# For nine of 32 scan steps TensorE forms u times B from u turned and a diagonal of B

**Profile.** How to read it: one execution, slowest core, us unless ns; L and a number is a source line. 1 busy time by engine, 2 the same in 40 slices (tenths; PEclk the granted TensorE clock), 3 DMA queues, 4 the chain that set the end, 5 groups by cost and what they waited for, 6 DMA issues and landing times. The chain is left out here.

```text
span 242.7 us, 3635 instructions; the slowest of 8 cores (241.3 to 242.7 us)
## 1 busy us (share of the span) xinstructions
PE 198.9 (82%) x1222; PEld 131.0 (54%) x1222; DVE 183.3 (76%) x431; ACT 116.2 (48%) x221; POOL 89.3 (37%) x134
## 2 busy tenths in 40 slices
PE   6589999875476596797999997899894999998981
PEld 6468576322122252342566564757693999974640
DVE  2257599999999989999869797748999529376542
ACT  8114699993668213522157532478730124323340
POOL 6134017754446426465784111202397000102111
PEclk9659999999957589999999999999977699999997
DMA  4879384310202030200000000000021210000000
GB/s 109 246 169 297 129 233 135 114 75 16 86 0 86 3 86 1 86 0 0 0 3 0 1 0 3 1 0 3 5 27 18 22 22 0 5 0 0 3 22 22
DMA packets 18588, 12.31 MB, mean 51 GB/s; under 512 B 11910, under 2 KB 17034, under 8 KB 18570
## 3 DMA queue, kind: packets, MB, share of 16 engines
q1 hardware_dynamic: 18570, 12.08, 18.2%
HBM read 11.25 MB, written 0.29 MB: 48 GB/s over the span
## 5 line engine op out<-in xcount | busy, mean ns | idle before, releaser
L913 POOL TENSOR_TENSOR shared_region<-shared_region,m_c_sb 128x512 f32<-128x512 f32 x31 | 39.3, 1266 | 18.6 <-DVE shared_region L1367 18.4
L1036 PE MATMUL m_yps<-shared_region,ident 128*128 128x512 f32 x64 | 37.6, 673 | 5.3 <-DVE m_g L1377 3.5
L1212 ACT ACTIVATE shared_region<-m_delta,m_a_neg 128x256 f32<-128x256 f32 x64 | 27.6, 496 | 13.7 <-DVE shared_region L1367 11.2
L1036 PEld LDWEIGHTS m_yps<-shared_region,ident 128*128 128x128 f32 x64 | 13.6, 218 | 10.4 <-issue 4.9
L1026 PE MATMUL m_Bps<-m_bc,m_sel 96*128 96x512 bf16 x22 | 9.3, 428 | 9.7 <-DVE shared_region L1367 9.7
L656 DVE SCALAR_TENSOR_TENSOR f_acc<-f_s,f_gate,f_acc 128x256 f32<-128x256 f32 x30 | 14.7, 491 | 3.1 <-ACT f_s L532 2.0
L1367 DVE TENSOR_TENSOR_SCAN shared_region<-shared_region,m_carry,m_Bps 128x256 f32<-128x256 f32 x22 | 15.8, 740 | 0.9
L1356 DVE TENSOR_TENSOR m_Bps<-m_u,m_Bps 128x512 f32<-128x512 f32 x22 | 14.9, 677 | 0.0
L1367 DVE TENSOR_TENSOR_SCAN shared_region<-shared_region,m_Bps 128x256 f32<-128x256 f32 x22 | 14.1, 674 | 0.8
L479 PE MATMUL m_front<-f_parts,f_zh 128*128 128x512 f16 x48 | 14.3, 379 | 0.4 <-ACT f_s L532 0.4
L909 POOL COPY m_carry<-shared_region 128x2 f32<-128x2 f32 x16 | 3.0, 185 | 30.1 <-DVE shared_region L1367 30.1
(11 more groups left out here) (404 smaller groups left out, 509.2 us busy)
## 6 DMA issues: line engine op xcount, KB each, us to landing
m_c_sb<-m_c_rows SPq DMA_DIRECT2D x8, 512.0 KB, 4.2
split_whole<-in_L_ffn_expert_w SPq DMA_DIRECT2D x8, 256.0 KB, 7.5
s_w_in<-in_L_attn_b_W_in SPq DMA_DIRECT2D x2, 656.0 KB, 7.6
m_w_conv<-in_L_attn_a_conv_w SPq DMA_DIRECT2D x1, 1024.0 KB, 9.3
x_res<-in_L_attn_a_x SPq DMA_DIRECT2D x2, 256.0 KB, 7.2
m_w_in<-in_L_attn_a_in_proj_w SPq DMA_DIRECT2D x1, 512.0 KB, 6.7
s_w_out<-in_L_attn_b_W_out SPq DMA_DIRECT2D x1, 512.0 KB, 8.8
shared_region<-s_y SPq DMA_DIRECT2D x32, 16.0 KB, 1.9
```

Source lines behind the costliest of these rows:

```text
L913: nc.gpsimd.tensor_tensor(hc[:, step % NHC], hs[:, step % NHS], bc_mid(c_sb[:, quad % 2, n % NCQ, :], KD), ALU.mult).then_inc(s_hc, 1)
L1036: nc.tensor.matmul(yps[:].rearrange("p k t -> p (k t)"), ident[:], hc[:, step % NHC].rearrange("p k t -> p (k t)"), start=(n == 0), stop=( ...
L1212: ins = nc.scalar.activation(dA[:, step % NDA, m, :], delta[:, h, m, :], ACT.Exp, scale=a_neg[:, m, n:n + 1])
```

**Timings so far.**

| | us |
|---|---|
| time, median of 3 runs (244.38 to 245.25) | 244.84 |
| profiled execution, its own time | 244.76 |
| span of the profiled execution, slowest core | 242.7 |
| TensorE busy (matmul) | 198.9 |
| VectorE busy | 183.3 |
| ScalarE busy | 116.2 |
| GpSimd busy | 89.3 |

**Computes.**

```python
delta = softplus(delta @ dt_proj_w.T + dt_proj_b)
deltaA = exp(delta[..., None] * A)
BX = (delta * xc)[..., None] * Bm[:, :, None, :]
_, hs = associative_scan(_scan_combine, (deltaA, BX), axis=1)
y = einsum('blhn,bln->blh', hs, Cm) + D * xc
out = y * silu(z) @ out_proj_w.T
```

**Patch.** For the steps 8, 10, 12, 14 of the first half and 3, 5, 7, 9, 11 of the second, u times B is made by TensorE. With the tokens on the partitions, the product is a matmul of u turned (tokens x channels) with a diagonal matrix of B's values of that state. So for each half TensorE turns B and C (`turn_b`) and u (`turn_u`), ScalarE copies both from PSUM (`take_b`, `take_u`), and for each such step ScalarE makes two diagonals of 128 x 128 (`diagonal`) and TensorE runs four float32 products, two for each block of channels (`inject` of TensorE), instead of the broadcast. VectorE leaves out its product in these steps. B and u turned share the PSUM bank `spare`. The third of four `split.high` pieces of ScalarE moves from the second half into the first; the two semaphores of ident and of the padding become one.

```diff
-    HT, XC, CV, Z, DBC, DT = range(6)
+    HT, XC, CV, Z, DBC, DT, BT, UT = range(8)
     WARM_UP = 10
+    BY_PE = (8, 10, 12, 14, NS + 3, NS + 5, NS + 7, NS + 9, NS + 11)
...
+        b_turned = sb("b_turned", [P, 2, TB, 2 * NS])
...
+        u_turned = (g[:].rearrange("p k t -> p (k t)"), y2[:].rearrange("p k t -> p (k t)"))
+        b_diag = hT[:].rearrange("p i (k t) -> p i k t", k=TB)
+
+        def dve_injects(step):
+
+            return sum(s not in BY_PE for s in range(step + 1))
+
+        B_TURNED, U_TURNED, DIAGONAL = range(3)
+        operands = [(B_TURNED, 0), (U_TURNED, 0), (DIAGONAL, 8), (DIAGONAL, 10), (DIAGONAL, 12), (B_TURNED, 1), (DIAGONAL, 14),
+                    (U_TURNED, 1)] + [(DIAGONAL, step) for step in BY_PE if step >= NS]
+
+        def operand(kind, of):
+            return operands.index((kind, of)) + 1
...
-        order = [(0, HT), (0, XC), (1, HT), (0, CV), (0, DBC), (0, Z), (0, DT), (1, XC), (1, CV), (1, Z), (1, DBC), (1, DT)]
+                        CV: turn_bank[:], Z: front[1][:], DBC: front[0][:], DT: front[1][:],
+                        BT: spare[:], UT: spare[:]})
+        order = [(0, HT), (0, XC), (1, HT), (0, CV), (0, DBC), (0, Z), (0, DT), (0, BT), (1, XC), (0, UT), (1, CV), (1, Z),
+                 (1, DBC), (1, BT), (1, DT), (1, UT)]
...
+            def turn_b(h):
+
+                pe.wait_ge(s_dlow, h + 1)
+                if h == 1:
+                    pe.wait_ge(s_inj, operand(U_TURNED, 0))
+                for t in range(TB):
+                    mm = nc.tensor.matmul(bank_of(h, BT)[:, 2 * NS * t:2 * NS * (t + 1)], dlow[R:R + 2 * NS, t * P:(t + 1) * P],
+                                          ident[R:R + 2 * NS, R:R + 2 * NS], start=(t == 0), stop=(t == TB - 1),
+                                          skip_group_check=True)
+                mm.then_inc(s_full, 1)
+
+            def turn_u(h):
+
+                pe.wait_ge(s_u, h + 1)
+                pe.wait_ge(s_inj, operand(B_TURNED, h))
+                for t in range(TB):
+                    for k in range(KD):
+                        mm = nc.tensor.transpose(bank_of(h, UT)[:, t * D + k * P:t * D + (k + 1) * P],
+                                                 u[:, h, k, t * P:(t + 1) * P], ident[:])
+                mm.then_inc(s_full, 1)
+
+            def inject(step):
+
+                h, n = divmod(step, NS)
+                wait_if(pe, s_scan, step - len(bx) + 1)
+                pe.wait_ge(s_inj, operand(DIAGONAL, step))
+                bank = bx[step % len(bx)]
+                for t in range(TB):
+                    for k in range(KD):
+                        mm = nc.tensor.matmul(bank[:, k, t * P:(t + 1) * P], u_turned[h][:, t * D + k * P:t * D + (k + 1) * P],
+                                              b_diag[:, BY_PE.index(step) % 2, t, :], start=(t == 0 and k == 0),
+                                              stop=(t == TB - 1 and k == KD - 1), skip_group_check=True)
+                mm.then_inc(s_B, 1)
...
-                    broadcast_B(step + 2)
+                    if step + 2 in BY_PE:
+                        inject(step + 2)
+                    else:
+                        broadcast_B(step + 2)
...
+            turn_b(0)
...
-            front_pieces = {0: lambda: convs(1, 3, 5), 1: lambda: convs(1, 5, 7), 2: lambda: convs(1, 7, 8),
+            front_pieces = {0: lambda: (convs(1, 3, 5), turn_u(0)), 1: lambda: convs(1, 5, 7), 2: lambda: convs(1, 7, 8),
                             3: lambda: (in_proj(1, Z, KD, 0), in_proj(1, Z, KD, 1)), 4: lambda: add_up(),
-                            6: lambda: x_proj(1), 8: lambda: dt_proj(1), 10: lambda: accumulate_skip(0)}
+                            6: lambda: x_proj(1), 8: lambda: (turn_b(1), dt_proj(1)), 10: lambda: accumulate_skip(0),
+                            15: lambda: turn_u(1)}
...
+            def take_b(h):
+                act.wait_ge(s_full, full(h, BT))
+                nc.scalar.activation(b_turned[:, h], bank_of(h, BT)[:, 0:TB * 2 * NS].rearrange("p (t n) -> p t n", t=TB),
+                                     ACT.Copy).then_inc(s_inj, 1)
+
+            def take_u(h):
+                act.wait_ge(s_full, full(h, UT))
+                nc.scalar.activation(u_turned[h], bank_of(h, UT), ACT.Copy).then_inc(s_inj, 1)
+
+            def diagonal(step):
+
+                h, n = divmod(step, NS)
+                at = BY_PE.index(step)
+                act.wait_ge(s_inj, operand(B_TURNED, h))
+                if at >= 2:
+                    act.wait_ge(s_B, BY_PE[at - 2] + 1)
+                for t in range(TB):
+                    ins = nc.scalar.activation(b_diag[:, at % 2, t, :], ident[:], ACT.Copy, scale=b_turned[:, h, t, n:n + 1])
+                ins.then_inc(s_inj, 1)
...
-            pieces = {0: lambda: split.square(act, 0), 1: lambda: split.square(act, 1), 2: lambda: split.square(act, 2),
-                      3: lambda: split.square(act, 3), 4: lambda: (take_conv(1), take_z(1)), 7: lambda: take_dlow(1),
-                      9: lambda: split.high(act, 0), 10: lambda: split.high(act, 1), 11: lambda: softplus(1)}
+            pieces = {0: lambda: split.square(act, 0), 1: lambda: (split.square(act, 1), take_b(0)),
+                      2: lambda: split.square(act, 2), 3: lambda: (split.square(act, 3), take_u(0), diagonal(8)),
+                      4: lambda: (take_conv(1), take_z(1)), 6: lambda: diagonal(10), 7: lambda: take_dlow(1),
+                      8: lambda: diagonal(12), 9: lambda: (take_b(1), split.high(act, 0)),
+                      10: lambda: (diagonal(14), split.high(act, 1)), 11: lambda: (split.high(act, 2), softplus(1))}
...
-            pieces = {0: lambda: split.high(act, 2), 1: lambda: split.high(act, 3), 2: lambda: ssd.rates(act),
-                      7: lambda: ffn.take_zT(act, 0), 10: lambda: ffn.take_zT(act, 1), 12: lambda: (ffn.tanh(act, 0), ffn.silu(act, 0, 0), ffn.silu(act, 0, 1)),
+            pieces = {0: lambda: (take_u(1), diagonal(NS + 3)), 1: lambda: (split.high(act, 3), diagonal(NS + 5)),
+                      2: lambda: ssd.rates(act), 3: lambda: diagonal(NS + 7), 5: lambda: diagonal(NS + 9),
+                      7: lambda: (diagonal(NS + 11), ffn.take_zT(act, 0)), 10: lambda: ffn.take_zT(act, 1), 12: lambda: (ffn.tanh(act, 0), ffn.silu(act, 0, 0), ffn.silu(act, 0, 1)),
...
+                if step in BY_PE:
+                    return
...
-                dve.wait_ge(s_bx, step + 1)
+                dve.wait_ge(*(s_B, step + 1) if step in BY_PE else (s_bx, dve_injects(step)))
```

More of the change, by code:

```diff
@@ L761, in phase_mamba_ffn @@
         s_pool = sem("pool_step")
-        s_id = sem("ident_ready")
-        s_pad = sem("conv_pad_ready")
+        s_id = sem("ident_and_conv_pad_ready")
         s_sel = sem("selectors_ready")
@@ L790, in phase_mamba_ffn @@
         s_bx = sem("bx_ready")
+        s_inj = sem("inject_operands_ready")
         s_dA = sem("dA_ready")
@@ L813, in phase_mamba_ffn @@
         bias.whole = g[0:bias.E + 2]
+        u_turned = (g[:].rearrange("p k t -> p (k t)"), y2[:].rearrange("p k t -> p (k t)"))
[7 more added lines that the diff above has]
+            return operands.index((kind, of)) + 1
         front_banks = ({HT: front[0][:], XC: front[1][:], CV: front[0][:], Z: yps[:].rearrange("p k t -> p (k t)"),
-                        DBC: front[0][:], DT: front[1][:]},
+                        DBC: front[0][:], DT: front[1][:],
+                        BT: spare[:], UT: spare[:]},
                        {HT: Bps[:, 1].rearrange("p i t -> p (i t)"), XC: mix_bank[:],
-                        CV: turn_bank[:], Z: front[1][:], DBC: front[0][:], DT: front[1][:]})
-        order = [(0, HT), (0, XC), (1, HT), (0, CV), (0, DBC), (0, Z), (0, DT), (1, XC), (1, CV), (1, Z), (1, DBC), (1, DT)]
+                        CV: turn_bank[:], Z: front[1][:], DBC: front[0][:], DT: front[1][:],
+                        BT: spare[:], UT: spare[:]})
+        order = [(0, HT), (0, XC), (1, HT), (0, CV), (0, DBC), (0, Z), (0, DT), (0, BT), (1, XC), (0, UT), (1, CV), (1, Z),
+                 (1, DBC), (1, BT), (1, DT), (1, UT)]
         def bank_of(h, use):
@@ L884, in _ @@
                                     pattern=[[-1, P]], channel_multiplier=1).then_inc(s_id, 1)
-            nc.gpsimd.memset(xc[:, :, 0:CT - 1], 0.0).then_inc(s_pad, 1)
+            nc.gpsimd.memset(xc[:, :, 0:CT - 1], 0.0).then_inc(s_id, 1)
             primer.constants()
@@ L982, in conv @@
                 if h == 0 and m == 0 and j == 0:
-                    pe.wait_ge(s_pad, 1)
+                    pe.wait_ge(s_id, 2)
                     pe.wait_ge(s_wc, 32)
```

**After the run.** Change in run time: +1.6%.

| | before | after |
|---|---|---|
| time, median of 4 runs each | 244.88 us | 248.83 us (248.13 to 249.81) |
| ratio after to before | | 1.0157, 95% interval 1.0122 to 1.0192 |
| span of the slowest core | 242.7 us | 246.1 us |
| VectorE busy | 183.3 us | 180.6 us |
| TensorE busy (matmul) | 198.9 us | 205.9 us |

What follows compares the result with a forecast made beforehand. VectorE was taken to bound the 32 scan steps, with TensorE's queue order at the start deciding: 244.8 - 6.1 (products) + 5.5 (start) + 0.5 (clock) + 1.5 (output projection) = 246.2 us, range 243.3 to 248.8 us.

Steps and rivals of the forecast that it cites:

- The direction: Whole kernel: slower than before by over 0.3%, chance 0.68; within 0.3% 0.14, faster by over 0.3% 0.18.
- the largest cost: First scan steps: turning u ahead of step 3's broadcast delays TensorE's queue, 5.5 us lost before the first product is saved.
- start: First scan steps: VectorE stands 2.6 us, then TensorE's backlog delays the sum of the squares; 5.5 us added.
- products: Selective scan: nine products of 677 ns leave VectorE, which sets the stage's length; 6.1 us saved.
- output projection: Second half: an injection ahead of the projection VectorE already awaited for 0.76 us makes it late; 1.5 us added.
- the idle TensorE would lose its clock at the start: Start of the scans: standing idle for 5 us may lower TensorE's clock there; 0.5 us added.
- The two prices given for it: Output projection in the second half: up to 2.7 us too late with a low TensorE clock, 0.3 us with a full one.
- The size of an injection: Each injection: eight TensorE matmuls of 128 columns, at most 1.89 us, in place of a 0.39 us broadcast.
- ScalarE had room for the diagonals: Scan steps with injections: making the diagonals on ScalarE fits in its idle time.

**Why the prediction was right, and what it missed.**

The forecast was slower, 246.2 us with 243.3 to 248.8 us as the range. Measured are 248.83 us, slower by 3.95 us; that is the very end of the range (0.03 us beyond the figure), 2.6 us over the likeliest value. The direction and the largest cost were right, and one term was missing. Without that term the forecast would hardly have held: with its own terms at their measured sizes the sum is 244.9 + 5.6 (start) - 6.1 (products) + 1.2 (output projection) = 245.6 us, only 0.7 us or 0.3% above the kernel before. That the kernel came out clearly slower is in good part due to a cost that the forecast did not have, and so partly luck.

- Main cause, predicted and shown: TensorE's queue runs in order, and the turning of u for the first half was put ahead of the broadcast for step 3, with a wait for a copy of ScalarE that comes behind two squares of the expert weights. VectorE, which sets the length of the stretch of 32 scan steps, stood 2.34 us there and 2.5 us more at steps 4 and 6. The prediction said that it would read the sum of the squares at 51.3 us, 5.5 us late; it read it at 51.41 us, 5.57 us late. With only the turning and the copy put elsewhere the time fell by 4.4 us to 245.12 us. With everything of the change but the nine products on TensorE (the injections) the kernel took 250.84 us, and its step 6 started 4.7 to 5.4 us later behind the first scan than before the change, on every core.
- The removal of nine products of 677 ns, 6.1 us, was sized right as work, but as a gain on VectorE it was not. This is the step that failed: the sum took the whole 6.1 us as time of VectorE. From step 6 to the last scan only 1.66 us came back. 3.4 us went into side operations of VectorE which now start while GpSimd's 1.27 us read-out (its product of the states and C) runs, and end after it; with the product in its place they had come later. One of them, the step size, took 1.51 instead of 0.73 us. With GpSimd's read-out cut to 0.20 us all of them took their short lengths. In that pair of kernels, the one before and the one with the start mended (turning and copy moved), the saving showed: from the first scan to the last the second was shorter by 6.1 us less its waits for TensorE, which is 4.3 us on the core that waited 1.9 us and 2.7 us on the four that waited 3.4 us. With the full read-out, five of the eight cores gained only 0.3 to 0.6 us there. The same effect gave 0.6 us back at step 6, where a side operation no longer stood beside a read-out (0.17 instead of 0.75 us).
- That the idle TensorE would lose its clock at the start was predicted with 0.5 us. It did lose it (0.73 from 34 to 44 us, 1.00 before), and eight matmuls took 3.62 instead of 1.89 us, but VectorE's scans ran meanwhile: the sum of the squares came 0.1 us behind the forecast made at full clock. The term was about 0.4 us too large. With the turning and the copy moved away TensorE did not stand idle there, and its clock was 1.00 from 34 to 44 us on the slowest core.
- The injection ahead of the first half's output projection was predicted with 1.5 us. VectorE's whole wait for the projection was 1.94 us, and what the change added to it was 1.2 us (0.76 us before). Part of that is the product saved in the same step, 0.68 us, which only let VectorE come earlier to the wait. The two prices given for it, 0.3 us too late at full clock and 2.7 us at a low one, are close to the whole waits on the eight cores of the kernel with only the start mended: 0.28 us at a clock of 1.00, 2.9 to 3.2 us at 0.72. With that injection moved behind the projection as well the kernel took 243.06 us, 1.2 us less by the ratios to the kernel before, a difference as large as their intervals. From the first scan to the last six cores were 0.8 us shorter and two 0.8 us longer; behind the last scan all were about 1.2 us or more shorter, at a higher clock of TensorE, and why is open.
- The size of an injection, at most 1.89 us, was a safe bound for full clock, where it took 1.05 us; at the lower clock it took 1.91 us. ScalarE had room for the diagonals: no wait of VectorE for ScalarE is listed in the scans.

By terms: 244.9 + 5.6 (start) - 6.1 (products) + 2.8 (side operations against the read-out, 3.4 less 0.6) + 1.2 (output projection) = 248.4 us, with 248.83 measured. The terms come from the two profiled executions, which lie 3.4 us apart; the medians lie 3.95 us apart, and that difference isn't explained.

The stretched operations fit the Trainium skill, "SBUF — State Buffer", section "Who interferes with whom". It says that VectorE and GpSimd share a port pair, that casts and tensor-scalar operations in the two-port modes contend for it, that an instruction of VectorE with two inputs in SBUF contends with one of GpSimd that reads SBUF, and that the one which comes second blocks until the first is through. The trace agrees: the step size, with both inputs in SBUF, took 1.51 us beside a read-out and 0.67 us without one, and the cast 0.68 against 0.28; the product of u and B, with one input in PSUM, kept its 0.68 us in both kernels, also where a read-out ran.

**What to carry to other kernels.**

When a new piece goes into an in-order queue, ask what its last operand waits for, and what stands behind the piece: here a turning of 1 us, with the wait for its operand, held a 0.39 us broadcast back by 5.6 us, and two moved calls gave 4.4 us back. When an operation is taken out of an engine's queue, the ones behind it move ahead into another engine's time; see whether they share something with what runs there, since the removed operation may have been the one that could run beside it. A kernel timed by its slowest core pays for the core whose TensorE clock is low: compare the cores of one run before a wait is given a single size. And a gain should be sought in the stretch that the edit touches: here moving one injection gave 0.8 us there on most cores and 1.2 us in a part of the kernel that it left as it was.

**What the runs showed of the hardware that was not expected.**

- A VectorE operation of 0.15 us on two columns per partition took 0.99 us beside a GpSimd product (L262 in the kernel before), and 0.15 us without it; the length in the trace includes the wait, so it doesn't show as idle time.
- Eight float32 matmul instructions of 128 columns took 1.05 us and four float32 transposes of 128 x 128 took 0.60 us at a granted clock of 1.00; at 0.50, the lower of the two levels (1.2 of 2.4 GHz), the eight took 1.91 us.
- In one execution of the kernel with the start mended, TensorE's mean clock from 76 to 88 us was 1.00 on two cores, 0.86 on one and 0.72 on five. From the first scan to the last the two took 76.9 us and the five 79.5 to 79.8 us. Their spans, 238.2 to 243.2 us, differ by more than that, since the first scan starts between 31.6 and 35.0 us. In the kernel before, the eight cores had 0.59 to 0.70 in that window, and 80.0 to 80.2 us.
- What comes behind the last scan was touched by none of the edits to TensorE's products, and took 128.0 to 128.4 us in the kernel before and the changed one, 127.0 to 127.2 us in the one with the start mended and one injection moved, and 130.2 us on one core of the one with only the start mended. In a pair of cores of these last two kernels, whose last scan starts at the same time within 0.3 us, TensorE's clock from 174 to 184 and from 184 to 194 us was 0.83 and 0.66 on the one with 128.3 us, and 1.00 and 0.83 on the one with 127.2 us.
